# Weight squarings taken row by row inside the attention loop, loads and projections in order of use, zero rows behind the last stack

## The chip, the cores and the metric

One NeuronCore of a Trainium2 chip runs one program for a whole transformer-like layer. The metric is the device time of one execution in microseconds (us). The engines work side by side and meet through semaphores: TensorE (PE: matrix products into the eight PSUM banks, called `ps`), ScalarE (ACT), VectorE (DVE), GpSimd (POOL), and SyncE (SP), whose queue issues nearly all transfers. Each engine takes its own instructions strictly in the order in which they are written.

## What is computed

Two batches of 512 tokens of width 512 go through three residual blocks. Only the part that the change touches is shown; `_l2_bounded` divides a weight matrix by its largest singular value if that is over 1.

```python
x = x + _L0_xattn_ref(_layernorm(x), ctx, ctx, ...)   # 16 heads of 32, causal, so 512 keys of ctx count
x = x + _L0_attn_ref(_layernorm(x), W_in, W_out, ...) # gated linear recurrence over time
x = x + _L0_ffn_ref(_layernorm(x), ...)               # shared expert + one of 32 routed experts

def _l2_bounded(W, bound=1.0):
    sigma = jnp.linalg.svd(W, compute_uv=False)[0]
    return W / jnp.maximum(sigma / bound, 1.0)
Win_n, Wout_n = _l2_bounded(W_in), _l2_bounded(W_out)
```

## The kernel before

The layer runs in stages: squarings, first layernorm and projections, attention loop, output projection and second layernorm, recurrence, third layernorm and routing, experts.

**Squarings.** No singular value is computed when none is needed. Each of the two 512x512 weights is multiplied with its own transpose four times over (`gram`, L1143: 16 matmuls of 128x512 each time, so 128 in all), in `f32r`, with ScalarE (L472, L475) and VectorE (L728, L731) copying a whole 128x2048 result out of PSUM between two of them, one matrix on four banks each. ScalarE sums the squares of the last products (L481), VectorE compares (L743 to L745), and `flag` says whether the largest singular values may be over 1. If the flag is set, TensorE, VectorE and ScalarE run a power iteration under `If(general > 0)`; with these inputs it is skipped, after each of the three has loaded the flag into a register (`value_load`, on TensorE L1211, behind the first four value products).

**Before the loop.** SyncE issues twelve loads (L304 to L315), the two recurrence weights first. Layernorm statistics and scaling of 8 token tiles on VectorE (L694 to L708), transposes on TensorE (L1169), copies to `xT` on ScalarE (L487). `project(u, i)` (L1186) makes the keys (i=0) or queries (i=1) of stack `u`, `values` products (L1160) make V.

**Attention loop.** A stack is four heads of one batch, so there are 8 stacks `u`; a stack has 8 steps (`PER_UNIT`): query tile q = step // 2 of 128 rows, two heads at a time. Work of later steps is placed ahead: in iteration `v` TensorE issues the scores of step v+1 (L1246, the mask L1249), the transposes of the probabilities of step v-2 (L1259, two banks 4 and 5), the value products (L1291), and part of a longer product on bank 7: queries of the next stack in steps 1 and 2, keys of the one after in steps 6 and 7, and in steps 4 and 5 (`FILL`, L1275) V of the second batch, later the output projection of the first. ScalarE takes exp (L526) and evicts one head's transposes (L536), VectorE takes the row maximum (L828), normalises (L837) and evicts the other head's (L847). Keys and queries are split in a high and a low part (ScalarE L497, VectorE L758), stored to HBM (`kq_parts`, L325) and loaded back in another layout (L331, `kst`, `qst`): per stack two stores and four loads for K, then the same for Q, each waiting for the one before. The scores of a stack cannot start before its `qst` is there. Between stacks 1 and 2 SyncE also issues 31 transfers of 256 KB that write zeros over `xs_sorted` and `ys_sorted` (L337, L340).

**Behind the loop.** Transposes of the second layernorm, four output products of the second batch (L1160), then the products of the recurrence with `wp_s` (L1160), whose load is issued behind the last stack's K and Q.

Of the kernel before, what the change touches and what calls it, by code (L numbers as in the profile page):

```python
# [5 lines left out]
B, T, D = 2, 512, 512  # L6
# [4 lines left out]
P = 128  # L11
# [38 lines left out]
def perceiver_layer(nc, x, ctxT, Wq, Wk, Wv, Wo, WinT, WoutT, WpT, gate_w, sg, su, sd, rg, ru, rd,  # L50
# [10 lines left out]
    with ExitStack() as ctx:  # L61
# [31 lines left out]
        spec = sb("spec", [P, 16])  # L93
        zero = sb("zero", [P, D])
# [35 lines left out]
        xn = [[place(f"xn{t}", 22528 + 512 * t, [D]) for t in range(NT)],  # L130
              [place(f"xn1{j}", 32768 + 512 * j, [D]) for j in range(2)], [rows[:, j, :] for j in range(2)]]
# [3 lines left out]
        g_a, g_p, g_junk = (place(n, 43008 + 2048 * j, [KD, 512]) for j, n in enumerate(("g_a", "g_p", "g_junk")))  # L135
# [4 lines left out]
        oT = place("oT", 22528, [KD, TOK])  # L140
        wo_s = place("wo_s", 26624, [KD, D])

# [39 lines left out]
        def w_down(w):  # L182
# [3 lines left out]
        ld_spec, ld_const, ld_x, ld_ctx, ld_wk, ld_wv, ld_wq, ld_wo, ld_rec, ld_gw = (  # L186
            sem(n) for n in ("ld_spec", "ld_const", "ld_x", "ld_ctx", "ld_wk", "ld_wv", "ld_wq", "ld_wo", "ld_rec", "ld_gw"))
# [3 lines left out]
        sp_conv, sp_sq, sp_ev0, sp_ev1 = sem("sp_conv"), sem("sp_sq"), sem("sp_ev0"), sem("sp_ev1")  # L191
        sp_sum, sp_tot, sp_flag, sp_done = sem("sp_sum"), sem("sp_tot"), sem("sp_flag"), sem("sp_done")
# [56 lines left out]

        def evicted_part(v):  # L250

            u, at_step = divmod(v, PER_UNIT)
            if at_step in EVICT and u + 1 < len(UNITS) and v:
                return u + 1, EVICT[at_step]

        def ln_bank(n, t):

            return 7 - t if n == 0 else t % 2
# [41 lines left out]
        def _(sp):  # L300
# [6 lines left out]
            sp.dma_start(cols[:, :], cols_in).then_inc(ld_const, 16)  # L307
            sp.dma_start(rows[:, :, :], rows_in).then_inc(ld_const, 16)
            sp.dma_start(xres, x.rearrange("(t p) n -> p t n", p=P)).then_inc(ld_x, 16)
            sp.dma_start(wk_s, rows_of(Wk, D)).then_inc(ld_wk, 16)  # L310
            sp.dma_start(cT, rows_of(ctxT, TOK)).then_inc(ld_ctx, 16)
# [6 lines left out]
            for u in range(len(UNITS)):  # L318
# [14 lines left out]
                if u == 1:  # L333

                    sp.wait_ge(zeroed, 1)
                    for t in range(SLOTS // P):
                        sp.dma_start(xs_sorted[t * P:(t + 1) * P, :], zero[:, :]).then_inc(filled, 16)  # L337
                    for t in range(GROUPS, SLOTS // P):

                        sp.dma_start(ys_sorted[t * P:(t + 1) * P, :], zero[:, :]).then_inc(ys_filled, 16)  # L340
# [60 lines left out]
        def _(pool):  # L401
# [12 lines left out]
            pool.wait_ge(ld_const, 48)  # L414
# [49 lines left out]
        def _(act):  # L464
# [6 lines left out]
            act.wait_ge(ld_spec, 32)  # L471
            nc.scalar.copy(spp[0][0], spw[0]).then_inc(sp_conv, 1)  # L472
            for s in range(3):
                act.wait_ge(sp_sq, 2 * s + 1)
                nc.scalar.copy(spp[0][(s + 1) % 2], ps[:, 0:4, :]).then_inc(sp_ev0, 1)  # L475
            act.wait_ge(zeroed, 1)
            for half in range(2):
                layernorm_root(0, half)
            for m in range(2):
# [20 lines left out]
            for t in range(NT):  # L500
                transposed_out(0, t)
# [1118 lines left out]
```

## Time and profile before

| | us |
|---|---|
| median of 3 runs (lowest to highest) | 1020.41 (1018.38 to 1020.77) |
| the profiled execution | 1019.16 |
| its span, first to last instruction | 1017.5 |
| PE / DVE / ACT busy in the span | 904.0 / 379.9 / 279.5 |
| first squaring on PE | 10.27 |
| first scores of the loop | 82.32 |
| first scores of the last stack | 277.02 |
| first product of the recurrence | 320.45 |

The profiled execution took 1.66 us more than its span, and 1.25 us less than the median. A busy PE is not a PE at its peak: a row that waits inside the engine counts as busy.

### The profile page before, as it was taken

To read this page: it belongs to the slowest core of one execution; us is meant where nothing else is said; L and a number is where in the kernel's file an instruction comes from. 1 tells how busy PE (TensorE), PEld (TensorE's weight loads), DVE (VectorE), ACT (ScalarE), POOL (GpSimd) and SP (SyncE) were. 2 spreads that over 40 slices of the span, in tenths; PEclk is the share of its full clock that TensorE was granted. 3 is DMA by queue.
4 is the path that set the end of the run, shared out by engine and by line. 5 is a ranking of instruction groups with operands and counts; after the bars stand their busy time and mean duration, and the time that the engine had idled before them with its cause. 6 is when DMAs were issued, how large, how long until landed. Compare 5 with 4: busy or idle time off the path is not lost.

```text
span 1017.5 us, 15222 instructions
## 1 busy us (share of the span) xinstructions
PE 904.0 (89%) x6184; PEld 511.7 (50%) x6184; DVE 379.9 (37%) x815; ACT 279.5 (27%) x581; POOL 39.6 (4%) x50
## 2 busy tenths in 40 slices
PE   5986869989879999978868999999999999998995
PEld 4733435555554444434635655654444544665673
DVE  1715647778883455667701011111010010011114
ACT  2513424455552765571400010010101000000000
POOL 0000000000000000000030000000000000000005
PEclk9997979999999999989988999999999999999998
DMA  9161944444645000046189999999999999999975
GB/s 371 73 168 41 364 123 125 125 125 125 187 164 230 1 1 1 0 165 248 59 342 423 429 425 376 426 429 373 429 427 427 426 428 426 428 427 426 424 314 167
DMA packets 45016, 271.32 MB, mean 267 GB/s; under 512 B 6160, under 2 KB 10768, under 8 KB 30992
## 3 DMA queue, kind: packets, MB, share of 16 engines
q1 hardware_dynamic: 36752, 259.55, 64.7%
q0 software_dynamic: 2240, 7.34, 2.0%
q10 hardware_dynamic: 5952, 3.41, 1.1%
q8 instruction: 51, 0.84, 0.3%
q14 instruction: 21, 0.17, 0.0%
HBM read 246.17 MB, written 24.12 MB: 266 GB/s over the span
## 4 chain that ended last, share of the span: by engine, by line
PE 53%; DMA 18%; DVE 15%; ACT 6%; SPq 4%; issue 3%; POOL 1%; DVEq 0%; POOLq 0%; ACTq 0%
DMA ring<-in_ru 13%; PE ps L1466 12%; PE ps L1395 8%; PE ps L1481 7%; PE ps L1186 5%; PE ps L1160 5%; PE ps L1381 4%; PE ps L1143 2%; PE ps L1259 2%; PE ps L1275 2%; DMA qst<-kq_parts 2%; PE ps L1246 2%; DMA kq_parts<-q_lo 1%; SPq L337 1%; DVE mx L828 1%
## 5 line engine op out<-in xcount | busy, mean ns | idle before, releaser
L1466 PE MATMUL ps<-ring,xeT 128*32 128x256 f32 (+1 forms) x1600 | 196.7, 471 | 13.0 <-DMA ring<-in_ru 8.5
L1466 PEld LDWEIGHTS ps<-ring,xeT 128*32 128x32 f32 (+1 forms) x1600 | 70.5, 122 | 110.0 <-issue 82.4
L1395 PE MATMUL ps<-xT,w_shared 128*128 128x256 f32 x512 | 116.0, 380 | 0.0
L1395 PEld LDWEIGHTS ps<-xT,w_shared 128*128 128x128 f32 x512 | 97.3, 190 | 25.9 <-issue 14.0
L1481 PE MATMUL ps<-ring,heT 128*32 128x128 f32 (+1 forms) x1600 | 97.2, 313 | 0.5 <-DVE heT L1100 0.5
L1011 DVE TENSOR_TENSOR rows<-zero,ps 128x256 f32<-128x256 f32 x32 | 13.5, 421 | 211.2 <-ACT zero L611 211.2
L1160 PE MATMUL ps<-xT,wp_s 128*128 128x512 f32 x192 | 83.3, 593 | 0.8 <-ACT xT L487 0.8
L1481 PEld LDWEIGHTS ps<-ring,heT 128*32 128x32 f32 (+1 forms) x1600 | 68.7, 121 | 29.7 <-issue 9.1
L526 ACT ACTIVATE pr<-ps,nmx 128x128 f32<-128x128 f32 (+3 forms) x128 | 66.3, 525 | 53.1 <-DVE nmx L829 53.1
L1246 PE MATMUL ps<-kst,qst 128*128 128x128 f32 (+3 forms) x128 | 58.8, 519 | 21.5 <-DMA qst<-kq_parts 14.8
L828 DVE TENSOR_REDUCE mx<-ps 128x2 f32<-128x256 f32 (+3 forms) x64 | 52.6, 822 | 54.9 <-PE ps L1249 54.8
L1100 DVE COPY heT<-ps 128x512 f32<-128x512 f32 (+1 forms) x34 | 19.3, 566 | 133.6 <-PE ps L1472 133.6
L1381 PE MATMUL ps<-w_shared,rows 128*128 128x512 f32 x128 | 62.9, 615 | 6.5 <-DVE rows L1011 6.5
L1160 PEld LDWEIGHTS ps<-xT,wp_s 128*128 128x128 f32 x192 | 36.5, 190 | 46.4 <-issue 46.4
L611 ACT ACTIVATE zero<-ps 128x256 f32<-128x256 f32 x32 | 12.3, 383 | 160.6 <-PE ps L1395 160.5
L1259 PE MATMUL ps<-consts,pr 128*128 128x128 f32 x320 | 50.3, 284 | 6.2 <-DVE pT L847 5.2
L634 ACT COPY ye<-ps 128x256 f32<-128x256 f32 (+1 forms) x34 | 10.9, 322 | 150.8 <-PE ps L1481 150.8
L1093 DVE TENSOR_TENSOR he<-ge,ps 128x512 f32<-128x512 f32 (+1 forms) x34 | 19.1, 563 | 87.0 <-PE ps L1466 87.0
L536 ACT COPY pT<-ps 128x128 f32<-128x128 f32 (+3 forms) x64 | 27.2, 425 | 78.0 <-PE ps L1259 78.0
L1246 PEld LDWEIGHTS ps<-kst,qst 128*128 128x128 f32 x128 | 27.0, 212 | 37.8 <-DMA qst<-kq_parts 18.3
L837 DVE TENSOR_SCALAR pr<-pr,rsum 128x128 f32<-128x128 f32 (+3 forms) x128 | 43.7, 384 | 2.3
L618 ACT ACTIVATE ge<-ps 128x512 f32<-128x512 f32 (+1 forms) x34 | 16.9, 497 | 90.9 <-PE ps L1466 90.9
(198 smaller groups left out, 1015.5 us busy)
## 6 DMA issues: line engine op xcount, KB each, us to landing
ring<-in_rg SPq DMA_DIRECT2D x32, 2048.0 KB, 15.9
ring<-in_ru SPq DMA_DIRECT2D x32, 2048.0 KB, 20.8
ring<-in_rd SPq DMA_DIRECT2D x32, 2048.0 KB, 12.3
kst<-kq_parts SPq DMA_DIRECT2D x32, 256.0 KB, 4.4
qst<-kq_parts SPq DMA_DIRECT2D x32, 256.0 KB, 4.3
xs_sorted<-zero SPq DMA_DIRECT2D x22, 256.0 KB, 5.2
wp_s<-in_WpT SPq DMA_DIRECT2D x1, 3072.0 KB, 13.6
xe<-xs_sorted POOLq DMA_DIRECT2D x12, 256.0 KB, 8.4
```

Source lines behind the costliest of these rows:

```text
L526: nc.scalar.activation(pr[v % 4][:, h, 0:n], ps[:, 2 * (v % 2) + h, 0:n], ACT.Exp, bias=nmx[:, v % 3, h:h + 1], scale=HD ** -0.5, accum_ou ...
L536: nc.scalar.copy(pT[v % 4][:, 0, 0:n], ps[:, 4, 0:n]).then_inc(at_ev0, 1)
L828: step(nc.vector.tensor_reduce(mx[:, v % 3, :], ps[:, 2 * (v % 2):2 * (v % 2) + 2, 0:n], AX.X, ALU.max))
L837: last = nc.vector.tensor_scalar(pr[v % 4][:, h, 0:n], pr[v % 4][:, h, 0:n], rsum[:, v % 3, h:h + 1], None, ALU.mult)
L1160: last = mm(dst, lhs(k), rhs(k), start=(k == 0), stop=(k == chunks - 1))
L1186: last = mm(ps[:, 7, :], w[:, c, k * P:(k + 1) * P], src[:, c, b * T:(b + 1) * T], start=(c == 0), stop=(c == KD - 1))
L1246: mm(ps[:, bank, 0:n], qst[u % 2][:, 2 * hp + h, q * P:(q + 1) * P], kst[u % 2][:, 2 * hp + h, 0:n], start=True, stop=True)
L1259: last = mm(ps[:, 4 + h, c * P:(c + 1) * P], pr[v % 4][:, h, c * P:(c + 1) * P], ident, start=True, stop=True, is_transpose=True)
L1381: last = mm(ps[:, t, :], hsT[m % 2][:, t * P:(t + 1) * P], w_down(w_shared)[:, c, :], start=(c == 0), stop=(c == CHUNKS - 1))
L1395: last = mm(ps[:, up_bank(m), 256 * half:256 * half + 256], w[:, k, c * P:(c + 1) * P], xT[:, k, tokens], start=(k == 0), stop=(k == KD - 1))
L1466: last = mm(ps[g * size:(g + 1) * size, bank, 0:width], xeT[:, k, r:r + size], w[:, k, g * width:(g + 1) * width], start=(k == 0), stop=(k ...
L1481: last = mm(ps[g * size:(g + 1) * size, Y_BANK, 0:width], heT[:, block, part * size:(part + 1) * size], w[:, c, g * width:(g + 1) * width] ...
```

## The change

**Memory.** The squarings get no buffers of their own: the weights are loaded into `spare` and the second half of `oT`, and the products go round through regions that are free at the time (`wo_s`, `oT`, `cT`, `xT`). Stack u squares matrix u % 2, so four squarings of each are spread over eight stacks.

```diff
-        spw = [place(f"spw{m}", 38912 + 2048 * m, [KD, 512]) for m in range(2)]
-        spp = [[place(f"spp{m}{j}", (43008, 45056, 47104, 18432)[2 * m + j], [KD, 512], f32r) for j in range(2)] for m in range(2)]
...
+        cR, oR, xR = (place(n, off, [KD, TOK], f32r) for n, off in (("cR", 8192), ("oR", 22528), ("xR", 4096)))
...
+        wo_r, spare_r = (place(n, off, [KD, 512], f32r) for n, off in (("wo_r", 26624), ("spare_r", 47104)))
...
+        GRAM_IN = [spare_r, oR[:, :, T:TOK], wo_r, spare_r, oR[:, :, T:TOK], cR[:, :, 0:T], spare_r, xR[:, :, 0:T]]
+        GRAM_OUT = [wo_r, spare_r, oR[:, :, T:TOK], cR[:, :, 0:T], spare_r, xR[:, :, 0:T]]
...
+        GRAM_STEP = 2
+        def one_bank(v):
+            return STEPS[v][1] < 2
```

**SyncE.** The first loads are in order of use, `x` and `ctx` in halves; the weights for the squarings come late. `wo_s`, whose place the squarings use, is loaded behind stack 2 once its squaring is done. The zero rows follow the last stack.

```diff
-            sp.dma_start(spw[0], rows_of(WinT, NCH)).then_inc(ld_spec, 16)
-            sp.dma_start(spw[1], rows_of(WoutT, D)).then_inc(ld_spec, 16)
...
+            load_half(xres[:, 0:NT // 2, :], xrows[:, 0:NT // 2, :], 0, ld_x)
             sp.dma_start(consts[:, :], consts_in).then_inc(ld_const, 16)
             sp.dma_start(wk_s, rows_of(Wk, D)).then_inc(ld_wk, 16)
+            load_half(cT[:, :, 0:T], ctx[:, :, 0:T], 0, ld_ctx)
+            sp.dma_start(cols[:, :], cols_in).then_inc(ld_bias, 16)
             sp.dma_start(wq_s, rows_of(Wq, D)).then_inc(ld_wq, 16)
             sp.dma_start(wv_s, rows_of(Wv, D)).then_inc(ld_wv, 16)
-            sp.dma_start(wo_s, rows_of(Wo, D)).then_inc(ld_wo, 16)
+            sp.dma_start(rows[:, :, :], rows_in).then_inc(ld_bias, 16)
+            load_half(xres[:, NT // 2:NT, :], xrows[:, NT // 2:NT, :], 1, ld_x)
+            sp.dma_start(spare, rows_of(WinT, NCH)).then_inc(ld_spec, 16)
+            sp.dma_start(oT[:, :, T:TOK], rows_of(WoutT, D)).then_inc(ld_spec, 16)
+            load_half(cT[:, :, T:TOK], ctx[:, :, T:TOK], 1, ld_ctx)
...
-                if u == 1:
-                    sp.wait_ge(zeroed, 1)
-                    for t in range(SLOTS // P):
-                        sp.dma_start(xs_sorted[t * P:(t + 1) * P, :], zero[:, :]).then_inc(filled, 16)
...
+                if u == 2:
+                    sp.wait_ge(sp_mm, 3 * KD)
+                    sp.dma_start(wo_s, rows_of(Wo, D)).then_inc(ld_wo, 16)
+
+            sp.wait_ge(zeroed, 1)
+            for t in range(SLOTS // P):
+                sp.dma_start(xs_sorted[t * P:(t + 1) * P, :], zero[:, :]).then_inc(filled, 16)
...
             sp.wait_ge(kq_mm, 2 * len(UNITS))
+            sp.wait_ge(sp_mm, 6 * KD)
             sp.dma_start(wp_s, rows_of(WpT, 3 * NCH)).then_inc(ld_rec, 16)
```

**ScalarE.** It copies all results of the squarings (`gram_out`, one row block of 128x512 in each of steps 2 to 5). In the steps with q < 2 (`one_bank`) it evicts the transposes of both heads, from one bank, and VectorE evicts none.

```diff
+            nc.scalar.copy(spare_r, spare).then_inc(sp_conv, 1)
+            nc.scalar.copy(oR[:, :, T:TOK], oT[:, :, T:TOK]).then_inc(sp_conv, 1)
...
+            def gram_out(u, r):
+                act.wait_ge(sp_mm, KD * u + r + 1)
+                if u < len(GRAM_OUT):
+                    nc.scalar.copy(GRAM_OUT[u][:, r, :], ps[:, 5, :]).then_inc(sp_ev, 1)
+                else:
+                    nc.scalar.activation(ps[:, 5, :], ps[:, 5, :], ACT.Square,
+                                         accum_out=squares[:, u % 2, r:r + 1]).then_inc(sp_ev, 1)
...
+                if one_bank(v):
+                    act.wait_ge(at_tr, 2 * v + 2)
+                    nc.scalar.copy(pT[v % 4][:, :, 0:n], ps[:, 4, 0:2 * n].rearrange("p (h n) -> p h n", h=2)).then_inc(at_ev0, 1)
...
             for v in range(len(STEPS)):
                 exps(v)
                 if v >= 2:
                     probs_out(v - 2)
+                u, at_step = divmod(v, PER_UNIT)
+                if GRAM_STEP <= at_step < GRAM_STEP + KD:
+                    gram_out(u, at_step - GRAM_STEP)
```

**VectorE.** No copies of squarings. The layernorm runs in two halves around the first K and Q; the comparison and the flag stand behind the loop.

```diff
+            normalised(0)
+            dve.wait_ge(ld_bias, 32)
+            lower_part(0, 0)
+            lower_part(0, 1)
+            normalised(1)
+            add_bv(0, 2)
+            add_bv(1, 3)
+            lower_part(1, 0)
```

**TensorE.** The 128 squaring matmuls at the start are gone; `gram_row` issues four of them in each of steps 2 to 5 of each stack, on bank 5. The load of the flag stands behind the eighth output product.

```diff
-            pe.wait_ge(sp_conv, 2)
-            for s in range(4):
...
-                gram(0, spp[0][s % 2]).then_inc(sp_sq, 1)
...
-                gram(4, spp[1][s % 2]).then_inc(sp_sq, 1)
...
+            for t in range(NT // 2):
                 transpose_tile(0, t)
...
             project(0, 0)
             pe.wait_ge(ld_wq, 16)
+            pe.wait_ge(ln_xT, NT // 2)
             project(0, 1)
+            pe.wait_ge(ld_wv, 16)
+            values_of(0)
+            values_of(1)
             project(1, 0)
...
+            for t in range(NT // 2, NT):
+                transpose_tile(0, t)
+            values_of(2)
+            values_of(3)
+
+            def gram_row(u, r):
+                if r == 0:
+                    pe.wait_ge(at_ev1, two_bank_steps(PER_UNIT * u))
...
+                if u or r:
+                    pe.wait_ge(sp_ev, KD * u + r)
+                w = GRAM_IN[u]
+                for k in range(KD):
+                    last = mm(ps[:, 5, :], w[:, k, r * P:(r + 1) * P], w[:, k, :], start=(k == 0), stop=(k == KD - 1))
+                last.then_inc(sp_mm, 1)
...
                     project(u + ahead, i, chunks)
+                if GRAM_STEP <= at_step < GRAM_STEP + KD:
+                    gram_row(u, at_step - GRAM_STEP)
                 if at_step in FILL:
                     fill(u, range(2 * (at_step - FILL[0]), 2 * (at_step - FILL[0] + 1)))
...
+            pe.wait_ge(at_ev0, len(STEPS))
+            pe.wait_ge(sp_ev, KD * len(UNITS))
+            mm(ps[:, 4, 0:2 * KD], ones32[:, :], squares[:, :, :].rearrange("p m r -> p (m r)"), start=True, stop=True).then_inc(sp_tot, 1)
             transpose_tile(1, 0)
             transpose_tile(1, 1)
             pe.wait_ge(at_o, len(UNITS))
+            pe.wait_ge(sp_flag, 1)
             wo_product(4)
...
             wo_product(7)
+            general = pe.value_load(flag[0:1, 0:1], min_val=0, max_val=1)
+            with pe.If(general > 0):
```

On TensorE, in step 4 of stack 0, before (transposes L1259, values L1291, filler L1275; `wv_s` is the weight of V, `cT` the context):

```order
L1259 MATMUL ps<-consts,pr_87 128x128 [waits at_ev0,at_p]
L1259 MATMUL ps<-consts,pr_87 128x128
L1259 MATMUL ps<-consts,pr_87 128x128 [waits at_ev1]
L1259 MATMUL ps<-consts,pr_87 128x128
L1291 MATMUL ps<-pT_89,vv 32x128 [waits at_ev1,at_ev0]
L1291 MATMUL ps<-pT_89,vv 32x128
L1291 MATMUL ps<-pT_90,vv 32x128 x2
L1275 MATMUL ps<-wv_s,cT 128x512 [waits kq_lo]
L1275 MATMUL ps<-wv_s,cT 128x512
```

and now (transposes L1292, values L1324, row block of the squaring L1260, filler L1308):

```order
L1292 MATMUL ps<-consts,pr_87 128x128 [waits at_ev0,at_p]
L1292 MATMUL ps<-consts,pr_87 128x128 x3
L1324 MATMUL ps<-pT_89,vv 32x128 [waits at_ev1,at_ev0]
L1324 MATMUL ps<-pT_89,vv 32x128
L1324 MATMUL ps<-pT_90,vv 32x128 x2
L1260 MATMUL ps<-spare_r 128x512 [waits sp_ev]
L1260 MATMUL ps<-spare_r 128x512 x3
L1308 MATMUL ps<-wv_s,cT 128x512 [waits kq_lo]
L1308 MATMUL ps<-wv_s,cT 128x512
```

A row block stands ahead of the filler and waits for ScalarE's copy of the block before (`sp_ev`); the transposes of this step no longer wait for VectorE (`at_ev1`). In step 3 the block is the last thing ahead of the next scores, in step 5 again ahead of the filler, in step 2 behind the queries.

In SyncE's queue between the last Q loads of stack 1 and the K stores of stack 2, before:

```order
L331 DMA qst_84<-kq_parts 32x4x512 x3
L337 DMA xs_sorted<-zero 128x512 [waits zeroed]
L337 DMA xs_sorted<-zero 128x512 x21
L340 DMA ys_sorted<-zero 128x512 x9
L325 DMA kq_parts<-k_hi 128x512 [waits at_s,kq_lo]
L325 DMA kq_parts<-k_lo 128x512
```

and now, one stack later, between stacks 2 and 3:

```order
L356 DMA qst_83<-kq_parts 32x4x512 x3
L361 DMA wo_s<-in_Wo 128x2048 [waits sp_mm]
L350 DMA kq_parts<-k_hi 128x512 [waits at_s,kq_lo]
L350 DMA kq_parts<-k_lo 128x512
L356 DMA kst_82<-kq_parts 32x4x512 [waits kq_st]
L356 DMA kst_82<-kq_parts 32x4x512 x3
```

The zeros left the place ahead of stack 2's keys; ahead of stack 3's keys there is now a load that waits for the last row block of stack 2 (`sp_mm`).

On TensorE behind the loop, from the last transposes ahead of the output products (`wo_s`) on, before:

```order
L1169 MATMUL ps<-consts,xn_60 128x128 x3
L1160 MATMUL ps<-wo_s,oT 128x512 x8
L1160 MATMUL ps<-xT,wp_s 128x512 [waits ln_xT,wo_x,ld_rec]
L1160 MATMUL ps<-xT,wp_s 128x512 x3
L1169 MATMUL ps<-consts,xn_59 128x128 [waits ln_xT,ln_xn]
```

and now:

```order
L1206 MATMUL ps<-consts,xn_60 128x128 x3
L1195 MATMUL ps<-wo_s,oT 128x512 x8
L1372 TENSOR_LOAD flag
L1372 ISA x2
L1373 COMPARE_AND_BRANCH
L1189 MATMUL ps<-win_s 128x512 [waits ln_xT,wo_x,ld_rec]
```

The flag's load and the branch moved here from between the first value products and the first scores; the rows from L1189 to the end of the branch are skipped, and then comes `ps<-xT,wp_s`.

## Rows read from the trace of the kernel before

**Rows 1.** Busy time by stretch: the loop; start:end, length, busy (x instructions), clock, DMA, GB/s.

```profile
82.30:302.50 220.20, 184.69 (x1384) 109.83 (x1384) 158.10 (x420) 106.28 (x337) 0.00 (x0) 0.93 0.51 155
```

**Rows 2.** Timeline to the first scores: start, length, engine, line, instruction, [idle before <-releaser].

```profile
10.27 32.12 PE L1143 MATMUL ps<-spp 128*128 128x512 f32 x128 [10.27 <-ACT spp L472]
...
45.07 3.69 PE L1169 MATMUL ps<-consts,xn 128*128 128x128 f32 x32
...
48.60 3.60 PE L1186 MATMUL ps<-cT,wk_s 128*128 128x512 f32 x8
...
62.71 13.90 PE L1160 MATMUL ps<-wv_s,cT 128*128 128x512 f32 x32
...
76.64 0.69 DVE L767 TENSOR_TENSOR vv<-ps,rows 128x512 f32<-128x512 f32 x1 [2.74 <-PE ps L1160]
...
82.32 0.45 PE L1246 MATMUL ps<-kst,qst 128*128 128x128 f32 x1 [5.71 <-issue]
```

**Rows 3.** First loads (issue to landing; stretch 30 to 40 us), then layernorm in the timeline.

```profile
spw<-in_WinT SPq DMA_DIRECT2D x1, 1024.0 KB, 4.8
...
30.00:40.00 10.00, 10.00 (x46) 8.29 (x45) 7.99 (x17) 3.45 (x3) 0.00 (x0) 1.00 0.01 3
...
30.13 0.68 DVE L694 BATCH_NORM_STATS2 bnst<-xres 128x6 f32<-128x512 f32 x1
...
33.49 1.28 ACT L468 ACT_TABLE_LOAD   x1
...
40.76 1.92 DVE L708 TENSOR_SCALAR xn<-xres,mv,rstd 128x512 f32<-128x512 f32 x4
```

**Rows 4.** SyncE's queue around the zeros, and the scores of stack 2 behind it.

```profile
102.79 15.34 SPq L337 DMA_DIRECT2D xs_sorted<-zero  x22
...
125.17 0.64 SPq L325 DMA_DIRECT2D kq_parts<-k_lo  x1
129.83 1.75 SPq L331 DMA_DIRECT2D kst<-kq_parts  x4
...
144.31 0.48 PE L1246 MATMUL ps<-kst,qst 128*128 128x128 f32 x1 [9.10 <-DMA qst<-kq_parts]
```

**Rows 5.** First scores of stacks 1, 5, 6 and 7.

```profile
108.08 0.33 PE L1246 MATMUL ps<-kst,qst 128*128 128x128 f32 x1 [2.25 <-DMA qst<-kq_parts]
...
226.49 0.33 PE L1246 MATMUL ps<-kst,qst 128*128 128x128 f32 x1 [0.60 <-DMA qst<-kq_parts]
...
251.60 0.40 PE L1246 MATMUL ps<-kst,qst 128*128 128x128 f32 x1
...
277.02 0.33 PE L1246 MATMUL ps<-kst,qst 128*128 128x128 f32 x1 [2.81 <-DMA qst<-kq_parts]
```

**Rows 6.** Inside stack 5: a ScalarE copy of 128x512, both halves of the filler, the next keys.

```profile
232.63 0.59 ACT L536 COPY pT<-ps 128x512 f32<-128x512 f32 x1 [0.43 <-PE ps L1259]
...
242.32 1.99 PE L1275 MATMUL ps<-wo_s,oT 128*128 128x512 f32 x4 [0.86 <-DVE q_lo L758]
...
245.25 1.88 PE L1275 MATMUL ps<-wo_s,oT 128*128 128x512 f32 x4
...
249.99 1.96 PE L1186 MATMUL ps<-cT,wk_s 128*128 128x512 f32 x4 [0.96 <-DVE xres L856]
```

**Rows 7.** PE by stretch after two waits: busy, then the granted clock as a share.

```profile
90.00:92.00 2.00, 2.00 (x7) 0.66 0.00 0
...
148.00:150.00 2.00, 2.00 (x9) 0.66 0.04 8
```

**Rows 8.** Behind the loop: first products of the recurrence, and the load that they need.

```profile
320.45 3.60 PE L1160 MATMUL ps<-xT,wp_s 128*128 128x512 f32 x8
...
327.13 1.10 PE L1160 MATMUL ps<-xT,wp_s 128*128 128x512 f32 x2 [0.77 <-ACT xT L487]
...
272.03 0.44 SPq L343 DMA_DIRECT2D wp_s<-in_WpT  x1
...
wout_s<-in_WoutT SPq DMA_DIRECT2D x1, 1024.0 KB, 17.6
```

More of the change, by code:

```diff
@@ L93, in perceiver_layer @@
         spec = sb("spec", [P, 16])
+        squares = sb("squares", [P, 2, KD])
         zero = sb("zero", [P, D])
@@ L248, in perceiver_layer, with two_bank_steps, kq_bank @@
         FILL = (4, 5)
+        GRAM_STEP = 2
+        def one_bank(v):
+            return STEPS[v][1] < 2
+        def two_bank_steps(v):
+            return sum(not one_bank(j) for j in range(v))
+        def kq_bank(u, i):
+            return 6 if (u, i) == (0, 1) else 7
         def evicted_part(v):
@@ L256, in ln_bank @@
         def ln_bank(n, t):
-            return 7 - t if n == 0 else t % 2
+            return t % 4 if n == 0 and t < NT // 2 else t % 2
         NB = NCH // P
@@ L763, in _, with row_max @@
-            lower_part(1, 0)
-            def add_bv(t, bank):
-                dve.wait_ge(v_mm, t + 1)
-                nc.vector.tensor_tensor(vv[:, t, :], ps[:, bank, :], rows[:, 0, :], ALU.add).then_inc(v_out, 1)
-            for t in range(NT // 2):
-                add_bv(t, 2 + t)
+            add_bv(2, 4)
+            add_bv(3, 5)
+            def row_max(v):
+                u, q, hp = STEPS[v]
+                n = (q + 1) * P
+                dve.wait_ge(at_s, v + 1)
+                if v >= 3:
+                    dve.wait_ge(at_exp, 2 * (v - 2))
+                step(nc.vector.tensor_reduce(mx[:, v % 3, :], ps[:, 2 * (v % 2):2 * (v % 2) + 2, 0:n], AX.X, ALU.max))
+                nc.vector.tensor_scalar(nmx[:, v % 3, :], mx[:, v % 3, :], -(HD ** -0.5), None, ALU.mult).then_inc(at_nm, 1)
@@ new lines, in _ @@
+            for v in range(len(STEPS) - 2, len(STEPS)):
+                probs_out(v)
+            dve.wait_ge(sp_tot, 1)
+            step(nc.vector.tensor_reduce(spec[:, 0:2], ps[:, 4, 0:2 * KD].rearrange("p (m r) -> p m r", m=2), AX.X, ALU.add))
+            step(nc.vector.tensor_scalar(spec[:, 10:12], spec[:, 0:2], 0.5, None, ALU.is_le))
+            step(nc.vector.tensor_tensor(spec[:, 12:13], spec[:, 10:11], spec[:, 11:12], ALU.mult))
+            nc.vector.tensor_scalar(flag[:, :], spec[:, 12:13], -1.0, 1.0, ALU.mult, ALU.add).then_inc(sp_flag, 1)
@@ L773, in _ @@
+            layernorm_scale(1, 0)
+            layernorm_apply(1, 0)
+            layernorm_apply(1, 1)
+            heads_out(len(UNITS) - 1)
+            layernorm_apply(1, 2)
+            layernorm_apply(1, 3)
+            for t in range(NT // 2, NT):
+                add_wo(t)
+                layernorm_stats(t, t == NT - 1)
+            layernorm_scale(1, 1)
             dve.wait_ge(sp_flag, 1)
@@ L1165, in transpose_tile @@
                 pe.wait_ge(ln_xn, n * NT + t + 1)
-                if n and t >= 2:
+                if n == 0 and t >= NT // 2:
+                    pe.wait_ge(ln_xT, t - 1 if t >= NT // 2 + 2 else NT // 2)
+                elif n and t >= 2:
                     pe.wait_ge(ln_xT, n * NT + t - 1)
```

319 lines of the change are left out of this document (144 added, 175 removed).

## The prediction

> **What bounds the kernel now.** I read the share of busy time first, then the stretches, then the timeline of TensorE at their borders. Up to 82.32 us no scores run: 32.1 us of PE time are the squarings, and behind them K, Q and V of the first stacks follow one after the other, though none of these needs a squaring [rows 2]. The loop from 82.3 to 302.5 us has PE busy for 184.7 of 220.2 us [rows 1]; VectorE has 158, ScalarE 106. So PE sets the pace, with two kinds of holes: short ones in each stack, where it waits for VectorE (0.86 ahead of the filler, 0.96 ahead of the next keys) [rows 6], and long ones at the start of a stack, where it waits for Q to come back from HBM: 2.25, 9.10, 0.60 and 2.81 us [rows 4, 5]. The 9.10 us are the zero transfers: SyncE issues them from 102.79 us on and gets to stack 2's low part of K only at 125.17 [rows 4]. Behind the loop the recurrence starts at 320.45 us [rows 8]; from there on the change alters nothing, and I carry a shift over unchanged.
>
> **Start of the loop.** Two chains end there, and the later one counts.
>
> PE's: the first megabyte of the span lands 4.8 us after its issue [rows 3], with an issue just under 1 us that is 5.7 us, now for half of `x`. Statistics of four tiles take 3.4 us (30.13 to 33.49), a table load 1.3, the scaling of four tiles 1.9 [rows 3], with two short operations between them (0.5): 12.8, and some 0.5 more for the transposes that trail it. Then PE has K and Q of stack 0 and K of stack 1 at 3.60 each, four value products in 13.90, four transposed tiles in half of 3.69 [rows 2]: 26.6 us, to 39.9; the last bias add (0.69) makes it 41. Loads arrive ahead of each use at the pace below.
>
> The other chain is K and Q by way of HBM. Before, 10.8 MB of first loads had landed soon after 30 us: from 30 to 40 us the transfers move 3 GB/s [rows 3]. Without `wo_s` 1 MB less is queued, 2.5 us at that pace, so the last lands near 28. K's store is ready at about 19 us but stands behind them in the same queue, and lands near 29.5. From the issue of K's loads to the scores it took 129.83 to 144.31, 14.5 us, with Q's store and loads in between [rows 4]. That gives 44.1. I take 44, so -38.3 us; the bounds are 41 (PE's chain) and 46 (Q as slow as after a backlog).
>
> **One stack.** A stack without disturbance takes 226.49 to 251.60, 25.1 us [rows 5]. It gets 16 matmuls of 128x512 in `f32r`, at 32.12/128 = 0.251 us: 4.0 us on PE. What hides part of it are the two holes of rows 6, 1.8 us together, if nothing else is late there. ScalarE gets four copies of 128x512 at 0.59 [rows 6], 2.4 us, and larger copies for the steps of one bank, and has room; but it works in order, and the exp of a step now stands behind a copy that waits for a row block. Going through a stack with these durations, the exp of step 3 ends some 0.2 us after PE could use it, the queries' high part comes 2.6 us later than now, the row block ahead of the filler covers that wait, and the hole ahead of the next keys stays at 0.85, since VectorE's row maximum of step 7 is as late as PE. VectorE loses four small copies. I find +2.7 us and take +2.8. The bounds are 4.0-1.8 = 2.2 (all holes filled) and 4.0+2.4 = 6.4 (nothing hidden, each copy in PE's way).
>
> **Stacks 0 to 6.** Before, from 82.32 to 277.02, 194.7 us [rows 2, 5]. Stack 0 took 25.8, of which 2.25 are a wait, and it ran at the lower clock: after the 5.71 us of idle ahead of it the granted clock is still 0.66 on average from 90 to 92 us, half speed (1.2 GHz) to about 91 [rows 2, 7]. Without the wait, and with the half of some 7 busy us given back, 20 are left. After, the idle ahead of it is shorter (41 to 44), and I take it that the clock stays at 2.4 GHz: 20+2.8, and 1.7 for stack 1's Q, which again comes late; so 24.5. Stacks 1 to 6 take 25.1+2.8 = 27.9 each, 167.4. The zeros no longer hold anything up: they follow the last K and Q, and SyncE has only `wp_s` behind them.
>
> **The new wait.** SyncE now stops ahead of `wo_s` until the last row block of stack 2 is done, in step 5, and stack 3's K and Q stand behind that wait, though K's parts are ready since step 1. From there: `wo_s`, 1 MB, 4.8 us as for the first megabyte [rows 3]; K's two stores behind it 1.2; issue gaps 0.2; then again 14.5 us from K's loads to the scores [rows 4]: 20.7. PE's own way from there to stack 3 is 245.25 to 251.60, 6.35 us [rows 5, 6]. So PE waits 14.3 us at the start of stack 3, more than the 9.10 us that go away. After 9.10 us of idle the clock was at half until about 149.3 (0.66 from 148 to 150), 5 us [rows 7]; at half speed that costs 2.7. Bounds of the sum: 12 (the row block a step earlier) and 21 (also the next Q late). Then stacks 0 to 6 take 24.5+167.4+14.3+2.7 = 208.9, **+14.2** against 194.7.
>
> **Behind the loop.** Stack 7 has its row blocks too: +2.8. The sum of squares and the flag fall into the time in which PE waits for the second layernorm. The load of the flag on PE moves from 77 us to between the last output product and 320.45. It cost PE 5.71 us of idle ahead of the first scores, with 0.69 of the last bias add in it [rows 2]: 5.0. That idle is gone at 77, which the 44 us contain, and comes back here, where nothing covers it: the tiles for the next transposes are ready, and the later wait of 0.77 [rows 8] doesn't shrink, as the transposes follow the first product. Half clock for 5 us follows, 2.7 again. Together **+10.5**; bounds 0+2.8 (the branch is fast here) and 2.8+5.7+4.5 = 13. The recurrence's weights: before, SyncE was done with the last Q at 272.03, 5 us ahead of stack 7, and the last of them landed 17.6 us after its issue near 273 [rows 8]. Now the zeros' 22.4 us [rows 4] come first; that makes 313 on the old clock against 320.45, and both the stack and the flag's load add to the margin. If that cover went, each us beyond it would be paid.
>
> The Trainium skill has a price for the branch: Advanced Engine Details and Errata, section Control Flow Timing, gives a compare-and-branch about 0.11 us. By it the 5.0 would be a fraction of 1 us; here the same four instructions cost PE 5.0, and the sum goes by that row.
>
> **Sum.** -38.3+14.2+10.5 = -13.6. On the profiled execution's 1019.16 that is 1005.6; the median of the runs is 1.25 us above it, so I forecast **1007**. The terms' own bounds (start 3 us either way, a stack 0.6 either way over eight stacks, wait 3, tail 3) give 1000 to 1014 around it.
>
> **Rivals.**
> *Slower: the row blocks hide nothing.* PE waits for ScalarE's copy of one block ahead of the next, ScalarE waits for PE's block ahead of its exp, and a stack grows by up to 6.4 us. The point is 4.5 us a stack: from there the change gains nothing. At 4.9, 2.1 us more than I take on eight stacks, it gives 1024; at 6.4, 1036. For it: both engines work in order, and the exp moved behind the block. Against it: a block is one step away from the next, a step lasts 3.1 us and a copy 0.59, and PE has holes in just these steps [rows 6].
> *The branch is cheap in its new place.* The 5.0 us may belong to what was around it at 77 us, not to the branch; then 7.7 us go: 999. For it: it is seen at one place only. Against it: it is the same instructions over the same skipped block, and PE has nothing else to wait for at either place. (The section named above speaks for this one.)
> *SyncE's wait costs nothing.* Stack 3's Q comes in time, and 17 us go: 990. For it: in every other stack the chain is about as long as the stack. Against it: the order of the queue, where K's stores can't pass `wo_s`.
> *The order of the loads brings less than it says.* If halves of `x` and `ctx` in short rows load slower, or PE waits for each in turn, the loop starts near 55 instead of 44: 1018.
>
> **How the numbers follow.** The forecast has 0.60, slower 0.12, the cheap branch 0.14, no wait 0.07, the late start 0.07. A difference of 0.3%, 3 us, is about what a measurement of this kernel can tell from no change: faster means below 1017.3, slower above 1023.5. The forecast, the cheap branch and no wait are faster, save 0.01 at the forecast's upper edge; the late start and a quarter of the slower rival lie within: faster 0.80, same 0.10, slower 0.10. The range leaves out the no-wait rival (0.07) and most of the slower one (0.10): 994 to 1020.
>
> **What would show it.** Right: first scores at 41 to 46 us; stacks of 27 to 29 us; no wait at stack 2, one of 12 to 17 us for `qst` at stack 3, with `wo_s` and then K's stores ahead of it in SyncE's queue; an idle of 5 us on PE marked as issue ahead of the first recurrence product, with half clock behind it; the recurrence 12 to 15 us earlier than 320.45. Wrong: stacks of 30 us and more with PE waiting for ScalarE's copies; scores that wait for loads at 50 us and later; a recurrence that waits for its weights.

## The result and the profile after

The changed kernel takes 994.39 us (median of 4 runs, 993.61 to 996.05) against 1019.39 for the kernel before in runs on the same chip (1017.74 to 1020.77): a ratio of 0.9758, interval 0.9736 to 0.9779, so 25 us faster. The forecast was 1007; the result lies at the lower end of the range of 994 to 1020. The profiled execution of after took 993.61 us, with a span of 992.0, against 1019.16 and 1017.5 of before: 25.5 us to be explained.

TensorE at the start of every stack, timeline of after (start and duration in us, engine, line, operation, tiles, count, in brackets the idle ahead and what ended it); these rows answer to [rows 2, 4, 5]:

```profile
44.89 0.30 PE L1272 MATMUL ps<-kst,qst 128*128 128x128 f32 x1 [2.12 <-DMA qst<-kq_parts]
...
68.49 0.62 PE L1272 MATMUL ps<-kst,qst 128*128 128x128 f32 x1
...
95.63 0.62 PE L1272 MATMUL ps<-kst,qst 128*128 128x128 f32 x1
...
138.16 0.47 PE L1272 MATMUL ps<-kst,qst 128*128 128x128 f32 x1 [14.82 <-DMA qst<-kq_parts]
...
167.11 0.62 PE L1272 MATMUL ps<-kst,qst 128*128 128x128 f32 x1
...
194.23 0.62 PE L1272 MATMUL ps<-kst,qst 128*128 128x128 f32 x1
...
221.35 0.62 PE L1272 MATMUL ps<-kst,qst 128*128 128x128 f32 x1
...
248.41 0.47 PE L1272 MATMUL ps<-kst,qst 128*128 128x128 f32 x1 [2.17 <-DMA qst<-kq_parts]
```

Scores start at 44.89 instead of 82.32. A stack takes 27.1 us and nearly the same each time (95.63 less 68.49, 221.35 less 194.23). The 9.10 us at stack 2 [rows 4] are gone, and 14.82 stand at stack 3. What makes them is SyncE's queue in the same stretch (SPq: its issues):

```profile
116.83 0.35 SPq L361 DMA_DIRECT2D wo_s<-in_Wo  x1
117.28 0.38 SPq L350 DMA_DIRECT2D kq_parts<-k_hi  x1
117.70 0.43 SPq L350 DMA_DIRECT2D kq_parts<-k_lo  x1
123.95 1.74 SPq L356 DMA_DIRECT2D kst<-kq_parts  x4
```

K's stores stand right behind `wo_s`, and it is 6.3 us from the second of them to the next issue (117.70 to 123.95), where the stacks behind have 2.4; from K's loads to the scores it is 14.2 us (123.95 to 138.16), nearly the 14.5 of [rows 4].

Inside a stack, TensorE in steps 2 to 7 of stack 5; it answers to [rows 6]:

```profile
205.80 1.50 PE L1260 MATMUL ps<-cR 128*128 128x512 f32 x4
207.14 0.33 PE L1272 MATMUL ps<-kst,qst 128*128 128x384 f32 x1
...
207.97 1.20 PE L1260 MATMUL ps<-cR 128*128 128x512 f32 x4
209.01 0.33 PE L1272 MATMUL ps<-kst,qst 128*128 128x384 f32 x1
...
210.44 1.20 PE L1260 MATMUL ps<-cR 128*128 128x512 f32 x4
211.47 1.88 PE L1308 MATMUL ps<-wo_s,oT 128*128 128x512 f32 x4
...
214.21 1.17 PE L1260 MATMUL ps<-cR 128*128 128x512 f32 x4
215.22 1.88 PE L1308 MATMUL ps<-wo_s,oT 128*128 128x512 f32 x4
...
219.96 1.96 PE L1223 MATMUL ps<-cT,wk_s 128*128 128x512 f32 x4 [0.96 <-DVE xres L846]
```

The four row blocks (L1260) push what follows back by 1.34, 1.04, 1.03 and 1.01 us, 4.4 together. The filler (L1308) has no idle ahead of it any more; the 0.96 ahead of the next keys is the only hole that is left in this stack.

Behind the loop, TensorE of after, from the last four output products on; it answers to [rows 8]:

```profile
289.64 7.03 PE L1195 MATMUL ps<-wo_s,oT 128*128 128x512 f32 x16
296.51 3.60 PE L1195 MATMUL ps<-xT,wp_s 128*128 128x512 f32 x8
301.40 1.12 PE L1206 MATMUL ps<-consts,xn 128*128 128x128 f32 x8 [1.30 <-DVE xn L753]
...
304.71 1.53 PE L1195 MATMUL ps<-xT,wp_s 128*128 128x512 f32 x3 [0.77 <-ACT xT L502]
```

TensorE's load of the flag and its branch lie between the first two rows, and no time does: the recurrence's first product follows the output products at once. VectorE does pay for its own load and branch, which now stand ahead of the last four scalings (L924 is the first operation behind them; "issue" marks idle time in which an engine waited for nothing that the profile shows):

```profile
298.71 0.18 DVE L748 RECIPROCAL rstd<-rstd 128x4 f32<-128x4 f32 x1 [0.36 <-ACT rstd L497]
300.41 0.16 DVE L924 TENSOR_TENSOR spec<-spec 128x1 f32<-128x1 f32 x1 [1.52 <-issue]
```

Those 1.52 us make the scaled tiles late, and TensorE waits 1.30 for them. Set against the prediction's own terms, on the profiled executions (us):

| term | forecast | after |
|---|---|---|
| first scores | -38.3 | -37.4 |
| stack 0 | 24.5 | 23.6 |
| six stacks | 167.4 | 162.7 |
| wait at stack 3, and the half clock behind it | 14.3 + 2.7 | 14.8 + 0.6 + 1.8 |
| stacks 0 to 6 against 194.7 before | +14.2 | +8.8 |
| start of stack 7 to the second product group of the recurrence | +10.5 | +6.2 |
| everything behind that | 0 | -3.1 |
| sum | -13.6 | -25.5 |

The 0.6 is what stack 2's 42.53 us (95.63 to 138.16) leave beside the wait and a stack of 27.12; the 1.8 is stack 3's 28.95 us (138.16 to 167.11) less 27.12. The last line but one can't be told from noise: with the same code behind that product group, eleven profiled kernels of this study (before, after and nine experiments) took between 685.6 and 690.7 us for it, before 690.4 and after 687.3.

### The profile page after: what moved, and what is told of

Its sections match the earlier page's. It is cut to its first block, busy times and chain, and to the rows that moved or that the text cites. A ratio compares the mean times of both kernels' runs of the same rounds, so it can differ in the third digit from the quotient of the medians.

```text
span 992.0 us, 15239 instructions
## 1 busy us (share of the span) xinstructions
PE 894.0 (90%) x6184; PEld 507.5 (51%) x6184; DVE 364.0 (37%) x780; ACT 290.0 (29%) x613; POOL 39.6 (4%) x50
## 4 chain that ended last, share of the span: by engine, by line
PE 56%; DMA 19%; DVE 13%; ACT 6%; issue 2%; SPq 2%; POOL 1%; DVEq 0%; ACTq 0%; POOLq 0%
DMA ring<-in_ru 14%; PE ps L1533 12%; PE ps L1462 8%; PE ps L1548 7%; PE ps L1223 5%; PE ps L1448 4%; PE ps L1195 3%; PE ps L1260 3%; PE ps L1292 3%; PE ps L1308 2%; PE ps L1272 2%; DMA qst<-kq_parts 2%; DMA kq_parts<-k_lo 2%; PE ps L1324 1%; DMA kq_parts<-q_lo 1%
## 5 line engine op out<-in xcount | busy, mean ns | idle before, releaser
L1272 PE MATMUL ps<-kst,qst 128*128 128x128 f32 (+3 forms) x128 | 53.4, 477 | 20.3 <-DMA qst<-kq_parts 19.1
L1292 PE MATMUL ps<-consts,pr 128*128 128x128 f32 x320 | 49.3, 287 | 2.1 <-DVE pT L837 1.8
L1292 PEld LDWEIGHTS ps<-consts,pr 128*128 128x128 f32 x320 | 36.5, 149 | 3.5 <-DVE pT L837 2.2
```

The lines of the kernel that those rows point to most:

```text
L1272: mm(ps[:, bank, 0:n], qst[u % 2][:, 2 * hp + h, q * P:(q + 1) * P], kst[u % 2][:, 2 * hp + h, 0:n], start=True, stop=True)
L1292: last = mm(ps[:, bank, first_col + c * P:first_col + (c + 1) * P], pr[v % 4][:, h, c * P:(c + 1) * P], ident, start=True, stop=True, is_t ...
```

## The experiments

### The wait at stack 3 is the queue's order

`a_wo_late` moves the load of `wo_s` in SyncE's loop by one stack:

```diff
-                if u == 2:
+                if u == 3:
                     sp.wait_ge(sp_mm, 3 * KD)
                     sp.dma_start(wo_s, rows_of(Wo, D)).then_inc(ld_wo, 16)
```

> The changed kernel with one load moved: the load of wo_s stands behind the keys and queries of stack 3 in SyncE's queue, not ahead of them. Theory (the wait at stack 3 is made by the queue's order alone): the 14.82 us ahead of stack 3 go, and with them the half clock behind it, 4.4 us at half speed worth some 2.2; about 977 us against 994.4. Rival (the keys and queries of a stack take about as long as a stack, so they are late in any case): a wait of 5 us or more stays at stack 3 or comes at stack 4, where wo_s then stands ahead of the next keys; 985 to 992 us.

It took 981.31 us, 0.9649 of before (0.9632 to 0.9666). SyncE and TensorE at that place:

```profile
115.44 1.74 SPq L356 DMA_DIRECT2D qst<-kq_parts  x4
117.23 0.43 SPq L361 DMA_DIRECT2D wo_s<-in_Wo  x1
```

```profile
121.50 1.96 PE L1223 MATMUL ps<-cT,wk_s 128*128 128x512 f32 x4 [0.97 <-DVE vv L782]
122.89 0.62 PE L1272 MATMUL ps<-kst,qst 128*128 128x128 f32 x1
...
279.53 3.60 PE L1195 MATMUL ps<-xT,wp_s 128*128 128x512 f32 x8
```

Q's loads now go out ahead of `wo_s`, stack 3 starts without idle, and stack 4 too. The recurrence starts 17.0 us earlier than in after (296.51), as expected; the profiled execution is 15.1 us shorter (978.53 against 993.61), with 1.8 us more in the part behind the second product group, and the medians differ by 13.1. So the time missed the expected 977 by 4 us: 1.8 of them are that part of the profiled execution, the rest was not located. The wait itself was made by the queue's order alone.

### The zero rows alone

`b_zeros_last` is the kernel before with the 31 zero transfers moved from stack 1's place in SyncE's loop to behind it.

```diff
-                if u == 1:
-                    sp.wait_ge(zeroed, 1)
-                    for t in range(SLOTS // P):
...
+            sp.wait_ge(zeroed, 1)
+            for t in range(SLOTS // P):
...
```

> The kernel before with one part of the change alone: the zero rows follow the last stack's keys and queries. Theory (as the prediction has it): the 9.10 us ahead of stack 2 go and the half clock behind it, worth 2.7, so -11.8 and about 1007.6 us; the recurrence's weights land some 8 us before their use. Rival (the cover is not enough): the first product of the recurrence waits for wp_s, and of the 11.8 us some 5 come back there: 1012 and more.

It took 1004.51 us, 0.9888 of before (0.9857 to 0.9919). Stack 2 starts without idle, and the recurrence's first product finds its weights there:

```profile
133.02 0.62 PE L1244 MATMUL ps<-kst,qst 128*128 128x128 f32 x1
...
307.05 3.60 PE L1158 MATMUL ps<-xT,wp_s 128*128 128x512 f32 x8
```

That product comes 13.4 us earlier than in before [rows 8], where 11.8 were expected. The time is 11 to 12 us shorter than that of before in runs beside it. So this part of the change was worth about half of the whole gain, and the change spent it again on the load of `wo_s`.

### The branch: its price, and what hides it

Two runs ask whether the 5 us of [rows 2] vanish in after because TensorE's sequencer (the part that goes through the instructions, loads registers and branches) does the load and the branch while the array, which multiplies, still works off what is queued. `a_sync_flag` makes the sequencer wait until nothing is queued:

```diff
             wo_product(7)
+            pe.wait_ge(wo_mm, NT)
             general = pe.value_load(flag[0:1, 0:1], min_val=0, max_val=1)
```

> The changed kernel with one wait more: ahead of the load of the flag TensorE waits until its own last output product is done. Theory (the load and the branch still cost 5 us of TensorE's sequencer, and vanish because the sequencer does them while the array works off 7 us of queued products): the array is empty when the load starts, an idle of 4 to 6 us marked as issue appears ahead of the first product of the recurrence, the half clock follows, and the time grows by 4 to 7 us, less what the later waits of 1.30 and 0.77 us absorb: 997 to 1001. Rival (the load and the branch are cheap at this place, for instance because the code behind the branch is already there): the idle is under 1 us and the time is within 1 us of 994.4.

`b_flag_early` does the opposite in the kernel before, where the wait for the bias adds had emptied the queue:

```diff
-            pe.wait_ge(v_out, NT // 2)
             pe.wait_ge(sp_flag, 1)
             general = pe.value_load(flag[0:1, 0:1], min_val=0, max_val=1)
             with pe.If(general > 0):
+                pe.wait_ge(v_out, NT // 2)
```

> The kernel before with one wait moved: TensorE's wait for the four bias adds stands in the skipped block and behind it, no longer ahead of the load of the flag, so that the load may be done while the four value products are still queued. Theory (cost of the sequencer, hidden where work is queued): the idle of 5.71 us ahead of the first scores shrinks to the bias add and a hand-over, about 1 us, and the time falls by 4.5 to 7 us, to about 1013. Rival (the 5 us belong to something else that the first scores wait for, or to code that is fetched only when the array has reached the branch): the idle stays above 4 us and the time within 1.5 us of 1019.4.

TensorE of `a_sync_flag`, then of `b_flag_early`:

```profile
290.01 7.03 PE L1195 MATMUL ps<-wo_s,oT 128*128 128x512 f32 x16
301.52 6.30 PE L1195 MATMUL ps<-xT,wp_s 128*128 128x512 f32 x8 [4.48 <-issue]
...
310.90 9.68 PE L1195 MATMUL ps<-xT,wp_s 128*128 128x512 f32 x22 [0.77 <-ACT xT L502]
```

```profile
78.06 0.33 PE L1246 MATMUL ps<-kst,qst 128*128 128x128 f32 x1 [0.78 <-DVE vv L767]
```

With the wait, 4.48 us of idle marked as issue appear, the granted clock falls to 0.50 (1.2 GHz) behind it, and eight matmuls take 6.30 instead of 3.60; the second product group comes 6.2 us later than in after (310.90 against 304.71), most of the 7.7 that the prediction had put there. Without the wait, the 5.71 us in before shrink to 0.78, as the theory says, and the first scores come 4.3 us earlier. The times follow less closely. `b_flag_early` took 1012.88 us, 0.996 of before (0.9948 to 0.9973), 4.0 us less where 4.5 to 7 were expected. `a_sync_flag` took 1003.06 us (0.9866 of before, 0.9847 to 0.9886), 9 to 11 more than after, and more than the 997 to 1001 expected. Its profiled execution took 998.12, 4.5 more than that of after; the other four took 1002.84 to 1004.86, with a lower mean granted clock (0.965 to 0.968 against 0.971), and where they spent the rest is open.

Two more split the price. `a_sync_load` keeps that wait and the load but has no branch; `a_sync_short` has a branch over 16 matmuls only. Below is the edit of `a_sync_short`, set against `a_sync_flag`; in `a_sync_load` the `If` is gone with its block.

```diff
             pe.wait_ge(wo_mm, NT)
             general = pe.value_load(flag[0:1, 0:1], min_val=0, max_val=1)
             with pe.If(general > 0):
-                pe.wait_ge(ld_rec, 48)
...
+                gram(0, win_s).then_inc(gp_mm, 1)
```

> The changed kernel with the extra wait of the run a_sync_flag, and without the branch: TensorE still loads the flag into a register, but the block for the general case is left out of its program. It splits the 4.48 us of idle that the wait laid open. If they belong to the branch and what stands behind it (the 16 KB of instructions that the trace shows arriving within that idle), the idle ahead of the first product of the recurrence falls under 1.5 us. If they belong to the load of the register, it stays at 4 us or more.

> As a_sync_load, but with a branch over a short block: 16 squaring matmuls in place of the whole power iteration, which is left out. If the time goes to instructions that have to be fetched because the branch lands far ahead, the idle is near that of a_sync_load, under 2 us. If a taken branch costs TensorE its time wherever it lands, it stays at 4 us or more.

The first product of the recurrence in `a_sync_load`, then in `a_sync_short`:

```profile
298.80 3.67 PE L1195 MATMUL ps<-xT,wp_s 128*128 128x512 f32 x8 [1.01 <-DVE xres L846]
```

```profile
300.83 3.67 PE L1195 MATMUL ps<-xT,wp_s 128*128 128x512 f32 x8 [1.43 <-DVE xres L846]
```

(Each ran once, in 996.06 and 997.43 us, so that only their rows are used here.) The load alone, with the hand-over of the added wait, leaves 1.01 us; the short branch adds 0.4; the long block makes 4.48. (The rows name VectorE's add of the last tile, but that product asks only for the fifth add, which was long done.) So the price hangs on the code that is jumped over. The transfers fit this: in `a_sync_flag` one packet of the instruction queue (16 KB) arrives inside the idle, in after one arrives while the products are still running, and in both a second one follows 3 to 4 us later. In `a_sync_load` none arrives from 288 to 304 us, in `a_sync_short` one between 301 and 302, when its idle is over. The instruction queue's rows, of `a_sync_flag` from 298 to 300 us and of after from 292 to 294 us (packets, MB, share of 16 DMA engines):

```profile
q8 instruction: 1, 0.02, 3.3%
```

```profile
q8 instruction: 1, 0.02, 3.2%
```

The Trainium skill, Runtime: NRT & Kernel Launch, section Instruction fetch mechanics, says that a taken branch to code outside the pages at hand must first fetch the page. The runs agree, and put 4.48 against 1.43 us on it here. That the packets are TensorE's is inferred from their times, and from `a_sync_load`, where VectorE branches as in after and no packet comes; shortening the block also shifts all code behind it, which these runs don't separate.

### What a row block costs

`a_rows_twice` issues each block's product twice, the second over the first; `a_no_rows` leaves the squarings, their copies and the waits on them out.

```diff
-                for k in range(KD):
+                for k in [*range(KD), *range(KD)]:
                     last = mm(ps[:, 5, :], w[:, k, r * P:(r + 1) * P], w[:, k, :], start=(k == 0), stop=(k == KD - 1))
```

> The changed kernel with every row block's four matmuls issued twice (the second product overwrites the first); ScalarE's copies stay as they are. It prices TensorE's part of a stack's growth. Theory (the blocks filled the holes of VectorE's making, and what is left is paid by TensorE in full): a block stands for some 1.1 us in a row of the timeline, so a stack grows from 27.12 to about 31.3 us, the first recurrence product comes some 33 us later, and the time is about 1027 us. Rival (the growth of 2.0 us was ScalarE's: its copies, and the exp behind them; then TensorE still has room): a stack stays under 29.5 us and the time under 1014.

```diff
             def gram_row(u, r):
-                if r == 0:
...
-                last.then_inc(sp_mm, 1)
+                pass
```

> The changed kernel without the row blocks: the squarings are left out (the flag stays zero), with ScalarE's copies of them and the waits on them; wo_s then waits for nothing. It asks what a stack takes in the new arrangement without its row blocks, and so whether the blocks' price is 2.0 us. Theory (the blocks fill holes that VectorE and ScalarE make): the holes come back, some 1.5 us beside the 0.96 ahead of the next keys, a stack takes 25.1 to 25.6 us, no 14.8 us at stack 3, and the time is near 961 us (eight times 2.0 and some 17 less than 994.4). Rival (evicting both heads' transposes at once had shortened the stack by itself, and the blocks cost more than 2.0): a stack takes 24.5 us or less.

`a_rows_twice` took 1024.33 us, 1.006 of before (1.0038 to 1.0082), `a_no_rows` 963.79 (0.9472, 0.9426 to 0.9519). A stack takes 30.83 us in the one (180.07 to 210.90). In the other three take 24.8 to 25.1; stack 4 takes 25.7, with the next Q a little late (0.18 us of idle), and stack 1 takes 26.6, with the granted clock at 0.50 from 82 to 84 us. A block of `a_rows_twice`, on TensorE:

```profile
191.65 2.42 PE L1260 MATMUL ps<-oR 128*128 128x512 f32 x8
193.90 0.34 PE L1272 MATMUL ps<-kst,qst 128*128 128x384 f32 x1
```

It takes 2.25 us in the row (191.65 to 193.90) where after has 1.34. TensorE of `a_no_rows` at the same steps as those shown of after above (here of stack 6):

```profile
204.34 0.74 PE L1256 MATMUL ps<-kst,qst 128*128 128x384 f32 x1
...
207.39 0.43 PE L1307 MATMUL ps<-pT,vv 128*32 128x128 f32 x8 [0.48 <-DVE oT L836]
208.68 1.98 PE L1291 MATMUL ps<-wo_s,oT 128*128 128x512 f32 x4 [0.86 <-DVE q_lo L771]
...
220.49 0.48 PE L1256 MATMUL ps<-kst,qst 128*128 128x128 f32 x1 [5.10 <-DMA qst<-kq_parts]
```

Without blocks the holes are back: 0.48 ahead of the value products and 0.86 ahead of the filler; also the scores behind a long product take 0.74 where they took 0.33 behind a block. So for the first 4.4 us of blocks a stack pays 2.0 to 2.3 against the three undisturbed stacks, and for a second set, with nothing left to fill, 3.7, which is what the four blocks' rows add on TensorE (8.1 in place of 4.4 us). ScalarE's copies add nothing that these rows show. The 5.10 at stack 7, 2.9 more than in after, is about what this kernel misses the expected 961 by. Some 1.0 of the 2.9 comes from the shorter stack: without its wait stack 6 is 2.4 us shorter than in after, and Q's stores go out only 1.4 us sooner in it. Most of the rest is the store of Q's low part, which took 4.4 us to land instead of 2.7; why is not shown.

### Four moves together

`a_all_four` moves `wo_s` as above; loads the second half of `ctx` and the gate's weights behind the first Q; has VectorE add a filler's result ahead of the row maximum of step 7; and puts two of the last four scalings ahead of VectorE's load of the flag.

```diff
+                if u == 0:
+                    load_half(cT[:, :, T:TOK], ctx[:, :, T:TOK], 1, ld_ctx)
+                    sp.dma_start(gw[:, :, :], rows_of(gate_w, E)).then_inc(ld_gw, 16)
...
-                if v + 1 < len(STEPS):
-                    row_max(v + 1)
                 u, at_step = divmod(v, PER_UNIT)
...
                         add_wo(u - QT_N)
+                if v + 1 < len(STEPS):
+                    row_max(v + 1)
...
+            layernorm_apply(1, NT // 2)
+            layernorm_apply(1, NT // 2 + 1)
             dve.wait_ge(sp_flag, 1)
```

> The changed kernel with four moves: wo_s behind the keys and queries of stack 3 (as in a_wo_late); the second half of ctx and the gate's weights behind the queries of stack 0; VectorE's bias or residual add of a filler ahead of the row maximum of step 7, not behind it; two of the last four scalings of the second layernorm ahead of VectorE's load of the flag. Theory: on a_wo_late's 981.3, the 2.34 us ahead of the first scores go (TensorE's own chain ends there), the hole of 0.96 ahead of the next keys goes in six stacks (5.8), and the 1.29 us behind the flag's load go: about 972 us. Rival for the hole (the transposes or the scores of the next step are as late): it comes back one row further on, and the time is 976 to 979.

It took 967.24 us (965.38 to 970.66), 0.9507 of before (0.9479 to 0.9535): 27 us less than after by the medians, 25.6 by the ratios, and the fastest kernel here that computes everything. TensorE at the places of the moves:

```profile
43.73 0.33 PE L1276 MATMUL ps<-kst,qst 128*128 128x128 f32 x1 [0.78 <-DVE vv L783]
...
194.05 1.98 PE L1227 MATMUL ps<-cT,wk_s 128*128 128x512 f32 x4
195.47 0.62 PE L1276 MATMUL ps<-kst,qst 128*128 128x128 f32 x1
...
268.79 3.64 PE L1199 MATMUL ps<-xT,wp_s 128*128 128x512 f32 x8
272.26 1.04 PE L1210 MATMUL ps<-consts,xn 128*128 128x128 f32 x8
```

The scores start behind TensorE's own chain, not behind Q; the next keys have no idle ahead; the transposes of the last tiles follow the recurrence's first product at once. Stacks 1 to 5 take 25.8 to 26.4 us. Stack 0 takes 21.03 instead of 23.6: the 0.97 ahead of its next keys is gone, and no half clock follows its start, worth some 1.7 (some 3.5 us at half speed in after), which the expectation of 972 did not have. The four moves were timed together only; what each brought is read from its rows.

## Why the prediction came out as it did

The direction and most of the places were right; on the profiled executions the gain was 25.5 us where the terms gave 13.6. Two terms make most of the difference, one stack (4.7) and the stretch behind the loop (4.3). That 994.39 lies inside 994 to 1020 at all is in part luck: the terms' own bounds ended at 1000, and 3.1 us of the profiled gain lie in a part that varies by as much with the same code. Point by point:

- **Start, right.** 44.89 against 44; the limit is Q's way through HBM (2.12 of idle for `qst`), as argued. That the clock stays at 2.4 GHz behind it was wrong: it was at 0.50 from 48 to 50 us. Stack 0 had the price of that and still took 0.9 less than forecast. How the 37.4 us divide among the squarings that are gone, the order of the loads and the branch was not run, save that moving TensorE's wait past the load and the branch (`b_flag_early`) brought the first scores of before 4.3 us forward.
- **The new wait, right.** 14.82 against 14.3, with the queue as described; `a_wo_late` gave the 17 us back.
- **One stack, mis-sized.** The step that failed is "what hides part of it are the two holes of rows 6, 1.8 us together", and the walk through a stack that ended at +2.7. Of these two holes the 0.96 ahead of the next keys stayed, as the walk had it, and the 0.86 ahead of the filler went whole. Holes that the prediction did not count went with it, ahead of the last transposes and the value products. In stack 5 of before, TensorE has:

```profile
240.34 0.44 PE L1259 MATMUL ps<-consts,pr 128*128 128x128 f32 x2 [0.43 <-DVE pT L847]
241.03 0.43 PE L1291 MATMUL ps<-pT,vv 128*32 128x128 f32 x8 [0.25 <-DVE oT L852]
```

In `a_no_rows`, where ScalarE evicts these transposes, 0.48 is left of them. Rows that stood behind a long product also get shorter. The price is 2.0 against the stack of 25.1 that the forecast took, under its lower bound of 2.2; over six stacks that is 4.7 us of the miss.
- **Behind the loop, the step that failed outright.** "That idle is gone at 77 [...] and comes back here, where nothing covers it": 7 us of queued products do. The prediction asked whether TensorE had other work to wait for, and not whether its sequencer had work in store. 7.7 us of the sum were not there. The rival "the branch is cheap in its new place" came true, though not by its reason: `a_sync_flag` shows that the branch costs 4.48 at the new place too, once the queue is empty. Nor does the price that the prediction cites from the Trainium skill (Advanced Engine Details and Errata, section Control Flow Timing), about 0.11 us, fit these runs: with nothing queued, the short branch added 0.4 us to the load alone and the long one 3.5. Things that were left out took some of the 7.7 back: 1.5 us for VectorE's load of the flag, and half clock twice, at the start of stack 7 (0.59 and 0.56 from 248 to 252 us) and near its end (0.56 and 0.58 from 272 to 276), where before has 1.00; so 6.2 in place of 10.5.
- **Carried over unchanged.** 3.1 us of the profiled gain lie there, inside the spread of that part among the eleven profiles; nothing in the change is known to make them.

## What to carry to other kernels

The branch on a computed flag cost nothing behind 7 us of queued matmuls and 4.5 us right behind a wait that had emptied the queue; so look at the last wait ahead of a branch, and at the length of the code that it skips. Work that was spread into a loop cost its time less most of the idle that it met, and the idle is to be read from all rows of the loop's period, the small ones too. A transfer that waits for a computation should not stand in one in-order queue ahead of transfers that others wait for: here it undid more than the change had gained by moving the zeros away from the same place.

## What the runs showed of the hardware

The granted clock, in after around the first scores (columns: stretch, its length, PE, PEld, DVE, ACT and POOL busy, PEclk, DMA share, GB/s):

```profile
46.00:48.00 2.00, 0.99 (x5) 0.81 (x5) 1.25 (x6) 1.51 (x8) 0.00 (x0) 0.74 0.44 134
48.00:50.00 2.00, 2.00 (x5) 0.97 (x4) 1.41 (x5) 0.86 (x4) 0.00 (x0) 0.50 0.97 237
50.00:52.00 2.00, 2.00 (x9) 1.01 (x9) 0.42 (x1) 0.36 (x3) 0.00 (x0) 0.90 0.79 158
```

2.12 us of idle ahead of 44.89 and a little work behind it were followed by some 3.5 us at 1.2 GHz. The same happened behind the 2.17 us at stack 7 of after. It did not behind 2.81 us at stack 7 of before (1.00 from 276 to 284 us), nor behind 2.02 at stack 7 of `a_all_four` (1.00 from 222 to 228), and stack 0 of `a_all_four`, with 0.78 and 1.18 us of idle, kept 1.00 throughout. So the length of one idle does not tell whether the clock falls; what does was not tried.

The clock also fell inside stacks of before, behind the three holes ahead of the last transposes, the value products and the filler (0.43, 0.25 and 0.87 us), for instance in stack 3 (columns: stretch, its length, PE busy, PEclk, DMA share, GB/s):

```profile
190.00:192.00 2.00, 2.00 (x5) 0.58 0.70 262
192.00:194.00 2.00, 2.00 (x9) 0.56 0.41 83
```

That stack took 26.8 us where the undisturbed one took 25.1. The same is seen in stack 2 of before (0.50 from 164 to 166 us) and in stack 1 of `a_no_rows`. Stacks 4 and 5 of before have the same holes and kept 1.00. In after, `a_rows_twice` and `a_all_four`, whose row blocks fill these holes, the clock in stacks 1 to 6 fell at most around the wait that `wo_s` makes. That suggests that the row blocks also keep the clock up; one profile of each kernel does not show it.
